# Identity matmuls at 71 places of TensorE's order in place of 14

### Which function is being tuned?

```python
q = (x @ wq).reshape(b, s, NH, HD).transpose(0, 2, 1, 3)
k = (x @ wk).reshape(b, s, NKV, HD).transpose(0, 2, 1, 3)
v = (x @ wv).reshape(b, s, NKV, HD).transpose(0, 2, 1, 3)
...
q = q * c + _rot_half(q) * sn
k = k * c + _rot_half(k) * sn
...
scores = jnp.einsum('bhqd,bhkd->bhqk', q, k) / jnp.sqrt(jnp.asarray(HD, x.dtype))
attn = jax.nn.softmax(scores + causal_bias, axis=-1)
out = jnp.einsum('bhqk,bhkd->bhqd', attn, v)
...
for e in range(E):
    h = jax.nn.silu(x @ wg[e]) * (x @ wu[e])
    out = out + comb[..., e:e + 1] * (h @ wd[e])
```

### What was edited?

FILL gets 71 entries in place of 14; the counts add up to 242 identity matmuls in place of 107. Three entries, for steps at the end, keep their counts, and so do some others; two large ones shrink (15 to 11 and 19 to 16), some grow, one goes away, and the new ones have 1 to 8 each. The numbers in PLACES shift by a few, so that steps of different engines change places in the merged order; among the steps of one engine the order stays.

```diff
 PLACES = {
...
-        "project": (382, 385, 389, 402, 456, 407, 418, 429, 416, 438, 446, 473, 468, 478, 580, 571, 581, 601, 611, 618, 620,
...
+        "project": (382, 387, 389, 402, 461, 407, 418, 429, 416, 438, 444, 479, 467, 481, 580, 571, 581, 604, 611, 618, 620,
...
 FILL = {
-    ("context_rows", 0, 0): 1, ("ln_features", 2, 1): 8, ("input3", 1): 15, ("maxima", 4, 0): 19, ("features", 0, 0, 0): 5,
-    ("features", 0, 1, 0): 5, ("features", 2, 1, 1): 11, ("features", 3, 0, 1): 7, ("project", 3, 0, 1, 0): 6,
-    ("project", 3, 1, 2, 1): 5, ("features", 3, 1, 2): 6, ("turn_x3",): 4, ("turn_probs3",): 5, ("turn_xn3",): 10,
+    ("context_rows", 0, 0): 4, ("maxima", 0, 0): 1, ("ternary_up", 0, 1): 1, ("keys_values4", 0): 3, ("ln_features", 1,
+    1): 1, ("ln_features", 2, 1): 6, ("turn2", 0, 0): 2, ("turn2", 0, 2): 3, ("query2", 1, 3): 1, ("turn2", 1, 1): 4,
+    ("spread", 4, 2): 1, ("turn2", 2, 1): 2, ("turn2", 3, 1): 1, ("values2", 1, 0): 2, ("values2", 1, 5): 1, ("up3", 1):
+    2, ("turn3", 0): 1, ("turn3", 1): 4, ("stage_out", 3, 0): 4, ("input3", 1): 11, ("ln_features", 4, 0): 6, ("gate3",
+    2): 3, ("up3", 2): 2, ("up3", 3): 6, ("context_rows", 4, 1): 5, ("maxima", 4, 0): 16, ("context_scores", 4, 0, 0):
+    2, ("context_values", 4, 0, 0): 1, ("ln_features", 4, 1): 1, ("stage_out", 4, 0): 2, ("features", 0, 0, 0): 5,
+    ("maxima", 4, 1): 2, ("context_scores", 4, 1, 0): 2, ("context_scores", 4, 1, 2): 1, ("context_turn", 4, 1): 3,
+    ("rows", 2, 0): 3, ("block", 2): 5, ("values", 1): 3, ("rows", 5, 1): 2, ("rows", 7, 1): 1, ("project", 0, 0, 1, 3):
+    5, ("features", 0, 1, 0): 8, ("features", 1, 0, 0): 1, ("project", 1, 2, 0, 1): 1, ("project", 1, 2, 0, 3): 1,
+    ("down", 0, 1, 6): 3, ("up", 1, 0, 1): 1, ("block", 52): 2, ("project", 1, 2, 1, 3): 1, ("project", 2, 0, 0, 2): 3,
+    ("block", 83): 3, ("turn", 39): 2, ("block", 93): 2, ("rows", 43, 0): 1, ("turn", 40): 3, ("features", 2, 1, 1): 12,
+    ("route", 2, 1): 5, ("down", 2, 1, 7): 1, ("features", 3, 0, 1): 7, ("project", 3, 0, 1, 0): 6, ("project", 3, 0, 2,
+    2): 2, ("project", 3, 2, 1, 0): 1, ("project", 3, 1, 1, 0): 4, ("project", 3, 2, 2, 1): 8, ("project", 3, 2, 2, 2):
+    1, ("turn", 51): 3, ("features", 3, 1, 2): 8, ("route", 3, 2): 2, ("turn_x3",): 4, ("turn_probs3",): 5,
+    ("turn_xn3",): 10,
 }
```

More of the change, by code:

```diff
@@ L410 @@
 PLACES = {
[L411 to L414, removed]
+        "masks": (2, 299),
+        "context_high": (0, 158),
+        "ln_stats": (3, 7, 77, 100, 114, 150, 236, 286, 297, 350, 368, 460),
+        "ln_rsqrt": (5, 10, 80, 103, 118, 151, 240, 288, 301, 353, 370, 470),
         "keys_high": (4, 202),
-        "ln_norm": (6, 15, 83, 108, 123, 154, 244, 291, 302, 355, 371, 530),
@@ L417 @@
-        "x_high": (10, 21, 89, 113, 127, 159, 306, 358),
-        "ln_features": (8, 18, 86, 111, 126, 153, 303, 357),
+        "ln_norm": (6, 15, 83, 108, 123, 153, 244, 291, 302, 355, 371, 529),
+        "x_high": (9, 21, 89, 113, 127, 157, 304, 358),
+        "ln_features": (8, 18, 86, 111, 126, 156, 303, 357),
         "context_low": (1, 166),
[L420 to L423, removed]
+        "x_low": (11, 23, 90, 117, 129, 164, 306, 360),
@@ L424 @@
+        "constants": (43,),
+        "keys_low": (14, 224),
+        "context_rows": (13, 22, 31, 50, 316, 320, 366, 372),
         "spread": (16, 24, 26, 190, 219, 223),
[L425 to L430, removed]
@@ L431 @@
-        "context_probs": (39, 41, 44, 48, 51, 62, 64, 69, 73, 79, 329, 333, 337, 347, 352, 387, 396, 398, 403, 413),
-        "context_values": (43, 52, 54, 57, 63, 71, 78, 82, 84, 85, 332, 336, 338, 351, 354, 404, 410, 412, 420, 424),
+        "context_max": (17, 25, 36, 53, 317, 321, 369, 376),
+        "maxima_out": (33, 59, 326, 381),
+        "place": (20, 27, 29, 200, 229, 231),
+        "maxima": (28, 56, 324, 379),
+        "context_scores": (35, 37, 40, 45, 47, 60, 61, 65, 68, 75, 327, 328, 335, 341, 348, 384, 391, 395, 399, 406),
@@ L433 @@
+        "absolute_sums": (12,),
+        "context_probs": (39, 41, 44, 48, 51, 62, 64, 69, 73, 79, 329, 333, 337, 347, 352, 388, 396, 401, 403, 413),
+        "context_values": (42, 52, 54, 57, 63, 71, 78, 82, 84, 85, 332, 336, 338, 351, 354, 404, 410, 412, 420, 424),
         "mean": (19,),
-        "mean_scale": (32,),
+        "mean_scale": (30,),
         "context_normal": (67, 88, 356, 439),
-        "context_features": (72, 94, 361, 443),
-        "context_turn": (70, 91, 359, 442),
+        "context_features": (72, 94, 361, 445),
@@ L438 @@
+        "context_turn": (70, 91, 359, 441),
         "query_weights_high": (81,),
[L439 to L442, removed]
+        "absolute_max3": (32,),
+        "stage_out": (74, 96, 106, 145, 225, 278, 295, 346, 364, 447),
+        "values_of2": (87, 101),
+        "add": (76, 98, 112, 147, 233, 281, 296, 349, 367, 455),
         "ternary": (34, 38),
@@ L448 @@
         "spread_max3": (55,),
-        "ternary_up": (93, 98, 120, 121),
+        "ternary_up": (93, 99, 120, 121),
         "scales3": (58,),
@@ L489 @@
         "query4_low": (313, 365),
[1 row of a table removed]
[L491 to L495, removed]
@@ L496 @@
-        "tokens": (378, 555, 612, 716, 1019, 1071, 1126, 1254, 1524, 1586, 1648, 1817, 1931, 1992, 2153),
-        "features": (374, 552, 603, 713, 1009, 1066, 1123, 1244, 1519, 1582, 1645, 1809, 1926, 1983, 2148),
-        "tokens_low": (380, 565, 616, 720, 1029, 1087, 1134, 1260, 1534, 1612, 1652, 1823, 1933, 1995, 2158),
-        "project": (382, 385, 389, 402, 456, 407, 418, 429, 416, 438, 446, 473, 468, 478, 580, 571, 581, 601, 611, 618, 620,
[5 rows of a table removed]
-        "rotate": (384, 391, 392, 411, 414, 423, 425, 441, 450, 485, 471, 487, 584, 575, 588, 613, 623, 651, 644, 717, 728,
[4 rows of a table removed]
@@ L510 @@
-        "rope": (388, 394, 401, 415, 421, 426, 431, 457, 465, 489, 483, 497, 589, 579, 595, 617, 654, 661, 646, 721, 736, 743,
[4 rows of a table removed]
-        "high": (395, 405, 408, 422, 435, 445, 453, 467, 475, 503, 512, 526, 604, 596, 599, 655, 665, 671, 663, 729, 745, 771,
[4 rows of a table removed]
-        "ones_beside_values": (400,),
-        "low": (397, 409, 417, 428, 444, 455, 477, 481, 498, 519, 525, 553, 636, 610, 630, 658, 674, 676, 680, 738, 764, 774,
[4 rows of a table removed]
-        "values_out": (463, 432, 606, 740, 830, 976, 1172, 1259, 1335, 1489, 1712, 1786, 1847, 1979, 2028, 2022),
@@ L527 @@
-        "rows": (419, 427, 434, 437, 449, 460, 466, 472, 495, 500, 509, 511, 531, 533, 546, 550, 677, 684, 690, 698, 708, 718,
[5 rows of a table removed]
-        "max": (430, 433, 436, 448, 462, 470, 492, 494, 501, 505, 515, 517, 537, 545, 549, 556, 681, 687, 694, 702, 712, 724,
[5 rows of a table removed]
-        "shift": (440, 451, 480, 506, 514, 522, 551, 561, 691, 707, 731, 758, 798, 841, 858, 883, 921, 928, 938, 967, 992,
-        998, 1012, 1022, 1198, 1233, 1248, 1273, 1309, 1345, 1378, 1395, 1414, 1441, 1481, 1484, 1503, 1516, 1532, 1542, 1716,
@@ L541 @@
-        1732, 1756, 1793, 1825, 1843, 1864, 1884, 2040, 2073, 2098, 2122),
-        "block": (452, 454, 469, 479, 482, 518, 520, 524, 527, 558, 559, 567, 693, 695, 706, 711, 715, 723, 726, 735, 755,
[6 rows of a table removed]
-        "probs": (458, 461, 476, 484, 490, 521, 523, 529, 535, 563, 570, 572, 697, 700, 710, 714, 719, 727, 742, 752, 761,
[6 rows of a table removed]
-        "select_x": (569,),
-        "values": (486, 488, 491, 504, 507, 536, 540, 542, 554, 573, 576, 577, 701, 704, 733, 744, 747, 751, 753, 772, 775,
[6 rows of a table removed]
-        "normalise": (496, 508, 510, 541, 557, 562, 578, 582, 756, 759, 807, 860, 863, 892, 923, 925, 965, 966, 994, 997,
@@ L565 @@
-        1023, 1025, 1039, 1041, 1250, 1305, 1318, 1346, 1381, 1383, 1423, 1444, 1472, 1475, 1518, 1522, 1541, 1544, 1557,
-        1559, 1761, 1768, 1814, 1862, 1866, 1892, 1908, 1913, 2097, 2100, 2133, 2141),
-        "turn": (499, 513, 516, 544, 564, 566, 583, 585, 765, 766, 827, 869, 871, 902, 931, 934, 973, 982, 999, 1003, 1026,
-        1030, 1042, 1043, 1266, 1320, 1324, 1360, 1388, 1403, 1427, 1450, 1490, 1495, 1526, 1528, 1545, 1548, 1560, 1562,
-        1772, 1781, 1828, 1868, 1872, 1895, 1915, 1917, 2101, 2115, 2140, 2143),
@@ L570 @@
-        "out": (502, 532, 538, 547, 568, 574, 586, 587, 768, 769, 829, 873, 875, 913, 936, 939, 978, 985, 1010, 1014, 1031,
-        1033, 1045, 1046, 1270, 1322, 1326, 1374, 1406, 1408, 1455, 1463, 1494, 1499, 1530, 1533, 1549, 1552, 1565, 1566,
-        1780, 1783, 1830, 1875, 1879, 1904, 1918, 1919, 2104, 2121, 2142, 2145),
-        "w_high": (493, 594, 560, 592, 528, 615, 548, 590, 1075, 1080, 1090, 1112, 1120, 1115, 1122, 1129, 1595, 1605, 1610,
[1 row of a table added]
+        "aw_high": (312, 345, 284, 330, 657, 652, 784, 849, 1191, 1228, 1243, 1348, 1718, 1736, 1807, 1877),
@@ new lines @@
+        "aw_low": (339, 385, 344, 342, 669, 705, 819, 887, 1251, 1235, 1353, 1396, 1853, 1856, 1887, 1882),
```

(68 more changed lines are left out.)

### What does the profiler show before the change?

The page is one execution under the profiler, slowest core; times in us unless marked ns, Lnnn a source line. Parts: engine busy times, 40 slices in busy tenths (PEclk is TensorE's granted clock), DMA queues, the critical chain, the costliest instruction groups (busy, mean ns, idle before and its releaser), DMA issues.

```text
span 681.4 us, 16044 instructions; the slowest of 8 cores (678.4 to 681.5 us)
## 1 busy us (share of the span) xinstructions
PE 612.3 (90%) x5871; PEld 523.4 (77%) x5871; DVE 523.5 (77%) x1432; ACT 339.1 (50%) x741; POOL 275.3 (40%) x387
## 2 busy tenths in 40 slices
PE   3998798468898899999999999999999999789888
PEld 2897675337677798889899888889998879557768
DVE  5556786877899999998479999976999745785553
ACT  2233446014456645767435776753576623264331
POOL 6613381211386425675203576750056340351000
PEclk9999999799989999999999999999999999999999
DMA  7500000001024100001031100001401013700320
GB/s 197 144 1 1 0 2 1 0 0 72 31 60 157 29 1 15 16 2 33 1 123 65 42 3 15 3 32 53 136 28 29 1 33 106 246 21 2 98 89 5
DMA packets 13286, 32.31 MB, mean 47 GB/s; under 512 B 2917, under 2 KB 6143, under 8 KB 13082
## 3 DMA queue, kind: packets, MB, share of 16 engines
q1 hardware_dynamic: 13210, 31.28, 15.1%
HBM read 31.21 MB, written 0.07 MB: 46 GB/s over the span
## 4 chain that ended last, share of the span: by engine, by line
PE 66%; DVE 20%; issue 6%; ACT 4%; POOL 3%; DMA 1%; SPq 0%; DVEq 0%; POOLq 0%; ACTq 0%
PE psum L1631 9%; PE psum L1698 5%; PE psum L1599 5%; PE psum L1569 5%; PE psum L1289 5%; PE psum L1606 4%; PE psum L1291 4%; PE psum L1290 4%; PE psum L1724 3%; PE psum L1658 3%; DVE q_parts L2486 2%; DVE negmax L2498 2%; PE psum L1712 2%; PE psum L1639 1%; PE psum L1603 1%
## 5 line engine op out<-in xcount | busy, mean ns | idle before, releaser
L1975 ACT ACTIVATE probs_block<-psum 128x512 f32<-128x512 f32 x136 | 79.1, 600 | 57.6 <-PE psum L1606 49.2
L2498 DVE TENSOR_REDUCE negmax<-psum 128x2 f32<-128x1024 f32 (+3 forms) x104 | 87.0, 847 | 10.1 <-PE psum L1579 4.9
L1239 POOL TENSOR_TENSOR q_shift<-ident,negmax 64x256 fp32r<-64x256 f32 x104 | 67.9, 653 | 60.2 <-issue 27.2
L1226 POOL TENSOR_TENSOR rot_sin<-rot_sin,rope 128x256 f32<-128x256 f32 x80 | 61.7, 771 | 68.4 <-DVE rot_sin L2471 67.2
L1631 PEld LDWEIGHTS psum<-v_ones,probs_block 128*64 128x64 f32 x2176 | 67.4, 138 | 10.7 <-issue 7.0
L1631 PE MATMUL psum<-v_ones,probs_block 128*64 128x65 f32 x2176 | 74.0, 224 | 0.2 <-ACT big L1981 0.2
L1227 POOL TENSOR_TENSOR rot_cos<-rot_cos,rot_sin 128x256 f32<-128x256 f32 (+1 forms) x88 | 64.8, 736 | 6.9
L2486 DVE TENSOR_TENSOR q_parts<-rot_cos,q_parts 64x256 fp32r<-64x256 f32 (+1 forms) x112 | 61.1, 545 | 3.7 <-ACT q_parts L1967 1.1
L1599 PE MATMUL psum<-q_parts,k_high 128*128 128x512 f32 x136 | 59.9, 441 | 0.9 <-ACT probs_block L1975 0.7
L1569 PE MATMUL psum<-k_high,q_parts 128*128 128x512 f32 (+3 forms) x208 | 55.5, 350 | 5.2 <-DVE negmax L2498 4.7
L1606 PE MATMUL psum<-q_shift,k_low 128*128 128x512 f32 x136 | 57.1, 420 | 0.3 <-POOL q_shift L1239 0.2
(11 more groups left out here) (385 smaller groups left out, 1561.5 us busy)
## 6 DMA issues: line engine op xcount, KB each, us to landing
stream<-in_expert_w SPq DMA_DIRECT2D x32, 384.0 KB, 3.6
stream<-in_expert_w SPq DMA_DIRECT2D x8, 768.0 KB, 6.8
aw<-in_attn_w SPq DMA_DIRECT2D x16, 224.0 KB, 2.6
wo_sb<-in_wo SPq DMA_DIRECT2D x4, 512.0 KB, 3.3
rope<-in_rope SPq DMA_DIRECT2D x1, 1024.0 KB, 6.0
nv_space<-in_nvw SPq DMA_DIRECT2D x1, 768.0 KB, 10.4
work<-in_l1wq SPq DMA_DIRECT2D x1, 512.0 KB
work<-in_l1wk SPq DMA_DIRECT2D x1, 512.0 KB
```

The source lines that it names most:

```text
L1239: ins = pool.tensor_tensor(q_shift[HD:P, g, :, cols], ident[mine, mine].unsqueeze(1).broadcast_to([HD, HPG, HD]), negmax[mine, i % 3, :].u ...
L1975: nc.scalar.activation(probs_block[:, b % PBUFS, :], bank[2 + b % SBUFS], ACT.Exp).then_inc(block_exp, 1)
L2498: nc.vector.tensor_reduce(negmax[:, i % 3, 2 * pair:2 * pair + 2], scores, AX.X, ALU.max, negate=True).then_inc(max_done, 1)
```

### How long did it take before?

| what | value |
|---|---|
| time, median of 3 runs | 684.18 us (683.68 to 685.5) |
| time of the profiled execution, and its span on the slowest core | 683.41 us, 681.4 us |
| TensorE matmuls busy | 612.3 us, 90% of the span |
| TensorE weight loads busy | 523.4 us, 77% |
| VectorE busy | 523.5 us, 77% |
| ScalarE, GpSimd busy | 339.1 us, 275.3 us |
| chain that ended last | TensorE 66%, VectorE 20%, issue 6% |
| identity matmuls | 107, all seen in the trace, from 10.8 to 654.8 us |
| mean granted TensorE clock of the eight cores | 0.977 to 0.987 of full speed |

### Did it help?

New time over old: 1.005, so close to no change.

The kernel after takes 687.64 us (median of 9 runs, 687.04 to 692.3), the kernel before in the same runs 684.8 us (682.96 to 686.1). The ratio is 1.005, with a 95% interval of 1.0035 to 1.0065: slower by 0.5%, about 3 us. The profiled execution of after took 692.3 us, the slowest of its nine, because one core (core 1, on which its page was taken) was late by some 7 us; the other cores' spans are 682.3 to 685.6 us, and I read those.

A forecast was written before the change was run, and what follows sets the result against it. TensorE was taken to bound the kernel, busy 612.3 of 681.4 us. From 684.2 us, 6 us regained from the clock and 3 us of delayed work gave 684.2 - 6 + 3 = 681 us, range 674 to 689 us.

The forecast's parts named there:

- The mechanism named for the gain: New identity matmuls ahead of three half-clock stretches keep TensorE's clock up; 6 us expected back.
- the one for the loss: In the layers' sweeps and at waits shorter than the matmuls put ahead, added matmuls delay real work; 3 us.
- 15 of the 135 new matmuls delay real work, 3 us: In the layers' sweeps and at too-short waits, 15 of 135 added matmuls were put as delaying real work, 3 us.
- two thirds of 9 us come back from the clock, 6 us: Three half-clock stretches would give back 9 us had the clock stayed up; about two thirds expected, 6 us.
- all three half-clock stretches: About 109.5 to 119, 194 to 197 and 231.5 to 238.5 us; 4.5, 1.5 and 3.2 us to give back.
- The stretch of 10 us up to 133 us: Given as 125 to 136 us, mostly waiting for VectorE; no gain counted.
- The way to the other side that the prediction named: Some 50 added matmuls overrun short gaps, 11 us, only 4 us come back: 691 us; slower by over 0.3% had 0.25.
- The second stretch: Half clock at 194 to 197 us; 1.5 us to give back had the clock stayed up.

### Why was the prediction wrong?

The prediction was 681 us and faster; the kernel took 687.64 against 684.8 us. The mechanism named for the gain exists, and so does the one for the loss; both terms were mis-sized, and together they turned the sign.

- **Main cause: identity matmuls where TensorE had no idle time.** The change puts 24 of them at 13 places inside the layers, where TensorE was already busy 98% of the time and at full clock. Put into the kernel before alone, these 24 made it slower by 4.6 us (689.16 us, ratio 1.0067, 1.0044 to 1.009); the change without them is level with before (1.0009, 0.9995 to 1.0024). In the traces of before and after the same products drift apart by 3.4 us just there, for 5.2 us of added matmuls. With only their waits for a PSUM bank kept, and no matmuls, the first two thirds of that stretch showed no drift at all.
- **The step "15 of the 135 new matmuls delay real work, 3 us"** was mis-sized. It named the layers as the busy part but did not count what the change puts there: 24 stand inside them, at steps ahead of which TensorE had no idle time. Besides the 3.4 us in the layers, the last layer paid 0.8 us. Against cores that were at full clock in both kernels, the first layer's sweeps paid 0.6 us, and the stages 0.1 us from 60 to 106 us and 0.3 us from 170 to 190 us. That is 5.2 us at least, the time of 24 matmuls. (The step's 0.225 us for one matmul, 3.83 us / 17, holds the last one's own 0.38 us; from start to start it is 3.45 / 16 = 0.216 us, and the 135 are 29 us.)
- **The step "two thirds of 9 us come back from the clock, 6 us"** was mis-sized too, and by more. Half clock went down from about 24 to 12 us on a typical core, as much as 6 us back would need if half of it were regained. The groups of the stages and the first layer, put in alone, gave 2.0 us (ratio 0.9971, 0.9955 to 0.9987), with their own price in it. As an estimate for the whole change, the 5.2 us paid less the 2.5 us that the products ended up late from 11 to 606 us leave 2.7 us that came back.
- **Why so little, first:** all three half-clock stretches were read from one core, the one that had most of them. Over 106 to 119 us core 4 was granted 0.61, cores 1 and 3 had 0.87 and 0.94, and the other five 1.00; four of those five were at half clock from 140 to 150 us instead. At 194 to 197 us only cores 3, 4 and 7 fell, and at 232 us core 4 was at half clock for about 7 us, five cores for about 3 us and two not at all.
- **Why so little, second:** a half-clock stretch cost less than half its length, as the cores of before show among themselves. From 190 to 227 us the same products take 37.76 us on the three cores with about 3 us of half clock and 37.02 us on the five without: 0.74 us, where 1.5 us were expected back. From 227 to 262 us they take 34.13 us on the two cores without, 35.1 to 35.3 us on the five with about 3 us, and 36.18 us on core 4: 1.0 and 2.05 us, where 3.2 us were expected. And from 106.5 to 169.5 us core 4 took 64.5 us and the others 62.0 to 63.1; after the change seven cores take 62.4 to 62.5. So 2.0 us came back on core 4, where 4.5 us were expected, and on the others 0.6 us or nothing.
- **Why so little, third:** another engine's wait comes next. From 140 to 150 us much of TensorE's work was the kernel's own 19 identity matmuls. On core 5 the scores behind them began 2.78 us earlier after (151.30 against 154.08 us), but the wait that came next was for VectorE's quantising, and at the stage's output product the lead was down to 1.29 us (160.29 against 161.58).
- **A cost that the prediction did not have:** four cores of after fell to half clock between 171 and 179 us, where none did before, and needed 0.8 to 1.5 us more than the other four from 170 to 190 us. With the groups of the stages and the first layer alone one core fell there. Why stays open.
- **Right:** the clock rose, and at 232 us, behind the short group that grew from 5 to 8, it held on all eight cores. The stretch of 10 us up to 133 us, which the prediction left out because TensorE mostly waits for VectorE, is still there on most cores after the change; what it costs was not measured.
- **The way to the other side that the prediction named** (groups that overrun short gaps while the clock comes back only in part) is what happened, with about half the price it gave and less back than its 4 us.

The second stretch in the kernel before, on core 4 and on core 5:

```profile
194.00:197.00 3.00, 3.00 (x11) 2.71 (x12) 2.89 (x8) 2.35 (x7) 2.60 (x4) 0.50 0.02 5
```

```profile
194.00:197.00 3.00, 2.87 (x19) 2.35 (x18) 2.89 (x7) 2.91 (x8) 2.37 (x4) 1.00 0.00 0
```

These two lines of core 5 of after show the third reason: the hidden values' last product of VectorE, and TensorE idle until it ends.

```profile
158.23 0.69 DVE L2274 TENSOR_TENSOR hq_bf<-nv_space,nvb 128x512 bf16<-128x512 f32 x1
```

```profile
159.06 0.38 PE L1515 MATMUL psum<-ident_bf,hq_bf 128*128 128x128 bf16 x4 [1.26 <-DVE hq_bf L2274]
```

### What carries over to other kernels?

Work that is added to hold the clock is free only in time that the engine would have idled, so look at the busy share of the very stretch: at 98% busy with a clock of 1.00 there was nothing to win, and two thirds of the added matmuls' time were paid. Before a stretch at half clock is counted as a gain, see on all cores whether it is there, and see which wait comes next; if another engine's work ends it, the faster clock only waits longer. What such a stretch costs can be read without a new run where some cores have it and others don't: compare how long the same products take on them. The better version here is a part of the change: the groups of the stages and the first layer alone took 683.37 us where the kernel before took 685.37.

### What did the runs show that I had not expected?

The clock's drops hang on very small shifts. In the kernel that keeps the 13 waits of the layers' groups and runs no matmuls for them, the products from 560 to 563 us run in the same order as before and within 0.2 us of the same time on core 5 (first transposes at 560.28 and 560.11 us, idle time of 0.60, 0.61 and 0.3 us ahead of the next three groups in both), and still that kernel's clock fell to 0.50 for 563.5 to 565.5 us on 7 cores and the kernel before's on 1. A drop that a trace does not show may therefore be one small shift away, and one that it does show may be on that core alone.

Nor had I expected how exactly two traces can be laid over each other: from 262 us on, by the median of six cores, matmuls of two kernels keep their distance within 0.04 us over stretches of 50 to 180 us in which neither differs, so a fifth of a microsecond lost at one place can be read directly. The intervals of 12 timed runs are 1 us and more to either side.
